# Gathers moved into the block ahead of them, a reordered table and idle matmuls in a graph and experts kernel

## The diff under test

There are three edits. POOL's first eight gathers move from the start of the ffn block into the route block, behind a new semaphore `nodes_ready`; their tiles and semaphores move into `FfnWeights`. VectorE makes `c.nodes` first and the table of experts behind it. TensorE runs idle matmuls of 512 columns on zeros: 12 in the preparation, between the transpose of tile 0 and its projection, and 14 in the route block, behind the last matmul of the list.

```diff
@@ prepare_phase, TensorE
             transpose(0, 0)
+            for _ in range(12):
+                pe.matmul(ps_e[0][:, :], c.zeros_bf[:, 0:P], c.zeros_bf[:, 0:D], start=True, stop=True)
             pe.wait_ge(values_in, 32)
             pe.wait_ge(proj_ready, 1)
 
             project(0, 0)
@@ route_phase
+        ps_idle = ps("idle", [P, D])
...
         @block.gpsimd
...
                 ins.then_inc(placed_far, 1)
+            pool.wait_ge(nodes_ready, 1)
+            for t in range(8):
+                f.gather(pool, c, x1_rows, t)
@@ route_phase, VectorE
+            dve.wait_ge(listed, 1)
+            link(dve.tensor_copy(listed_f[:, 2], ps_list[:, 0]))
+            link(dve.tensor_tensor(listed_f[:, 2], listed_f[:, 2], ps_list[:, 1], ALU.add))
+            link(dve.tensor_scalar(listed_f[:, 0], listed_f[:, 2], 0.0, float(NT * P), ALU.is_equal, ALU.mult))
+            link(dve.scalar_tensor_tensor(listed_f[:, 1], listed_f[:, 2], -1.0, listed_f[:, 0], ALU.add, ALU.add))
+            dve.tensor_copy(c.nodes[:, :], listed_f[:, 1]).then_inc(nodes_ready, 1)
             link(dve.tensor_tensor(reached[:, :, :], c.count[0:1, 0:FT].unsqueeze(2).broadcast_to([1, FT, NX]),
                                    cum[0:1, :].unsqueeze(1).broadcast_to([1, FT, NX]), ALU.is_ge))
             link(dve.tensor_reduce(expert_f[:, :], reached[:, :, :], AX_X, ALU.add))
             link(dve.tensor_scalar(expert_f[:, :], expert_f[:, :], float(NX - 1), None, ALU.min))
             link(dve.tensor_copy(c.expert[:, :], expert_f[:, :]))
-            dve.wait_ge(listed, 1)
-            link(dve.tensor_copy(listed_f[:, 2], ps_list[:, 0]))
...
-            link(dve.tensor_copy(c.nodes[:, :], listed_f[:, 1]))
@@ route_phase, TensorE
             ins.then_inc(listed, 1)
+            for _ in range(14):
+                pe.matmul(ps_idle[:, :], c.zeros_bf[:, 0:P], c.zeros_bf[:, 0:D], start=True, stop=True)
@@ ffn_phase
-        rows = sb("rows", [P, R, XROW])
+        rows, gathered = f.rows, f.gathered
...
             def gather(t):
-                if t >= R:
-                    pool.wait_ge(y_ready, t - R + 1)
-                pool.indirect_dma_start(out=rows[:, t % R], out_offset=None, in_=x1_rows,
-                                        in_offset=bass.IndirectOffsetOnAxis(ap=c.nodes[:, t:t + 1], axis=0)).then_inc(gathered[t % R], 16)
-
-            for t in range(R):
-                gather(t)
+                pool.wait_ge(y_ready, t - R + 1)
+                f.gather(pool, c, x1_rows, t)
+
@@ FfnWeights
+        self.rows = sb("ffn_rows", [P, 8, XROW])
+        self.gathered = [ctx.enter_context(nc.semaphore(f"ffn_gathered{i}")) for i in range(8)]
+
+    def gather(self, pool, c, x1_rows, t):
+        pool.indirect_dma_start(out=self.rows[:, t % 8], out_offset=None, in_=x1_rows,
+                                in_offset=bass.IndirectOffsetOnAxis(ap=c.nodes[:, t:t + 1], axis=0)).then_inc(self.gathered[t % 8], 16)
```

More of the change, by code:

```diff
@@ L1122, in _, with route_phase @@
             tiles(pe, None, NT, 4, step)
-def route_phase(nc, c, f, W1, b1, W2, b2):
+def route_phase(nc, c, f, x1_rows, W1, b1, W2, b2):
     C = 7
@@ L1161, in route_phase @@
         ps_list = ps("list", [P, 2, FT])
+        ps_idle = ps("idle", [P, D])
         ordered, chosen_ready, counted = sem("ordered"), sem("chosen_ready"), sem("counted")
-        rows_known, valued, listed = sem("rows_known"), sem("valued"), sem("listed")
+        rows_known, valued, listed, nodes_ready = sem("rows_known"), sem("valued"), sem("listed"), sem("nodes_ready")
         placed, placed_far, placed_act = sem("placed"), sem("placed_far"), sem("placed_act")
@@ L1270, in _ @@
             link(dve.tensor_copy(c.expert[:, :], expert_f[:, :]))
-            dve.wait_ge(listed, 1)
-            link(dve.tensor_copy(listed_f[:, 2], ps_list[:, 0]))
-            link(dve.tensor_tensor(listed_f[:, 2], listed_f[:, 2], ps_list[:, 1], ALU.add))
-            link(dve.tensor_scalar(listed_f[:, 0], listed_f[:, 2], 0.0, float(NT * P), ALU.is_equal, ALU.mult))
-            link(dve.scalar_tensor_tensor(listed_f[:, 1], listed_f[:, 2], -1.0, listed_f[:, 0], ALU.add, ALU.add))
-            link(dve.tensor_copy(c.nodes[:, :], listed_f[:, 1]))
         @block.tensor
@@ L1319, in ffn_phase @@
         ps_y = [ps(f"y{i}", [P, D]) for i in range(2)]
-        gathered = [sem(f"gathered{i}") for i in range(R)]
         y_out = [sem(f"y_out{i}") for i in range(2)]
@@ L1542, in gnn_ffn @@
         node_update_phase(nc, c, f, x, sums, x1_rows, Wr, br, W1, W2)
-        route_phase(nc, c, f, W1, b1, W2, b2)
+        route_phase(nc, c, f, x1_rows, W1, b1, W2, b2)
         ffn_phase(nc, c, f, x1_rows, y)
```

## What the kernel has to compute

```python
# graph layer, on feat = layernorm(x)
e = leaky_relu(el[src] + er[dst])              # el, er: attention logits, 8 heads of 64
a = softmax of e over the edges of each dst
x = x + segment_sum(feat_v[src] * a, dst)

# experts, on xf = layernorm(x)
router_logits = xf @ Wr + br
topk_logits, topk_idx = top_k(router_logits, 1)
topk_gates = softmax(topk_logits)              # over one value
for e in range(8):
    oe = relu(xf @ W1[e] + b1[e]) @ W2[e] + b2[e]      # 512 -> 256 -> 512
    out = out + where(topk_idx == e, topk_gates * oe, 0)
x = x + out
```

## The kernel as it stood

| what | before |
|---|---|
| median of 3 runs | 1748.38 us (1748.25 to 1750.87) |
| the profiled execution: its own time | 1745.64 us |
| the profiled execution: its span | 1743.7 us |
| TensorE matmul busy | 1471.7 us (84%) |
| VectorE busy | 1283.5 us (74%) |
| POOL busy | 955.7 us (55%) |
| ScalarE busy | 541.9 us (31%) |

### Its profile

How to read it: one execution, slowest core, us unless ns; L and a number is a source line. 1 busy time by engine, 2 the same in 40 slices (tenths; PEclk the granted TensorE clock), 3 DMA queues, 4 the chain that set the end, 5 groups by cost and what they waited for, 6 DMA issues and landing times. The chain is left out here.

```text
span 1743.7 us, 40516 instructions
## 1 busy us (share of the span) xinstructions
PE 1471.7 (84%) x8584; PEld 1201.8 (69%) x8585; DVE 1283.5 (74%) x3464; ACT 541.9 (31%) x2056; POOL 955.7 (55%) x1084
## 2 busy tenths in 40 slices
PE   4999939888888898888888879888886994899996
PEld 3888827667777676666676767766676994566664
DVE  6756568878878788878887878878857998455553
ACT  1321112222222222222322323233228994122221
POOL 1300047777777777777777777777740001444442
PEclk9999969999999899989999999999995555899998
DMA  5444358878888888888888888888859994333331
GB/s 190 150 134 133 126 168 238 237 236 242 247 248 244 242 248 247 241 250 254 255 253 254 252 252 254 268 257 258 255 161 322 339 327 168 112 123 122 120 116 41
DMA packets 136684, 374.15 MB, mean 215 GB/s; under 512 B 23344, under 2 KB 27442, under 8 KB 136204
## 3 DMA queue, kind: packets, MB, share of 16 engines
q0 software_dynamic: 75968, 250.03, 48.8%
q1 hardware_dynamic: 52316, 93.79, 15.8%
q10 hardware_dynamic: 8208, 28.58, 4.8%
HBM read 320.29 MB, written 54.70 MB: 215 GB/s over the span
## 5 line engine op out<-in xcount | busy, mean ns | idle before, releaser
L591 POOL DMA_INDIRECT msg_rows<-node_table,msg_index x832 | 794.7, 955 | 237.8 <-issue 225.3
L862 PE MATMUL msg_ps_sum<-msg_message,msg_hot 128*128 128x260 f32 x3328 | 834.1, 405 | 27.8 <-DVE msg_message L650 22.4
L862 PEld LDWEIGHTS msg_ps_sum<-msg_message,msg_hot 128*128 128x128 f32 x3328 | 646.2, 200 | 130.1 <-issue 32.1
L650 DVE TENSOR_TENSOR msg_message<-msg_rows,msg_ps_chain 128x2048 f32<-128x2048 f32 x208 | 473.1, 2274 | 0.0
L764 ACT COPY msg_stage<-logit 128x48 bf16 x832 | 190.6, 231 | 174.9 <-issue 103.5
L847 PEld LDWEIGHTS msg_ps_chain<-msg_stage,msg_hotT 128*128 128x128 bf16 x2496 | 87.2, 96 | 181.0 <-issue 137.1
L847 PE MATMUL msg_ps_chain<-msg_stage,msg_hotT 128*128 128x16 bf16 x2496 | 93.6, 170 | 131.4 <-ACT msg_stage L764 123.4
L632 DVE TENSOR_SCALAR msg_hot<-lane,step_dst 128x128 f32<-128x128 f32 x832 | 186.5, 294 | 0.0
L459 PE MATMUL prp_ps_v<-proj,prp_xT 128*128 128x264 f32 x784 | 185.7, 391 | 1.0 <-ACT prp_xT L390 1.0
L770 ACT ACTIVATE msg_ps_chain<-msg_z 128x32 f32<-128x32 f32 x208 | 41.7, 201 | 455.7 <-DVE msg_z L644 332.3
L459 PEld LDWEIGHTS prp_ps_v<-proj,prp_xT 128*128 128x128 f32 x784 | 147.6, 193 | 24.6 <-issue 1.1
(11 more groups left out here) (191 smaller groups left out, 1322.9 us busy)
## 6 DMA issues: line engine op xcount, KB each, us to landing
msg_dst_wide<-dst_rows ACTq DMA_DIRECT2D x52, 512.0 KB
msg_rows<-node_table,msg_index POOLq DMA_INDIRECT x832, 3.8
node_table<-prp_row SPq DMA_DIRECT2D x49, 260.0 KB, 2.1
sums<-msg_out SPq DMA_DIRECT2D x49, 260.0 KB, 3.9
upd_agg<-sums SPq DMA_DIRECT2D x49, 260.0 KB, 4.1
x_rows<-upd_row SPq DMA_DIRECT2D x49, 257.0 KB, 4.9
prp_xt<-in_x SPq DMA_DIRECT2D x48, 256.0 KB, 2.8
upd_xt<-in_x SPq DMA_DIRECT2D x48, 256.0 KB, 5.2
```

What stands on the lines that cost most here:

```text
L591: pool.indirect_dma_start(out=rows[:, r, j], out_offset=None, in_=table, in_offset=bass.IndirectOffsetOnAxis(ap=index[:, r, j:j + 1], axis ...
L650: dve.tensor_tensor(message[:, b, :, 0:D].rearrange("p g (h f) -> p g h f", h=H), rows[:, q, :, 0:D].rearrange("p g (h f) -> p g h f", h=H ...
L862: ins = pe.matmul(ps_sum[:, half * BANK:][:, bass.ds(at, SUM // 2)], hot[:, q, j], message[:, q % 2, j, half * (SUM // 2):(half + 1) * (SU ...
```

## On the chip

| what | before | after |
|---|---|---|
| median | 1748.93 us (1744.58 to 1750.87, 6 runs) | 1756.44 us (1754.14 to 1759.88, 6 runs) |
| the profiled execution: its own time | 1745.64 us | 1759.88 us |
| the profiled execution: its span | 1743.7 us | 1757.8 us |
| TensorE matmul busy | 1471.7 us | 1482.8 us |
| POOL busy | 955.7 us | 954.8 us |

The account below looks back on a forecast made before the run. The prediction took the ffn stage to be bound by TensorE, so a later start of its first tile moves the end. Its terms: 6.0 - 0.2 + 2.2 = +8.0 us, so 1756.4 us, range 1752.0 to 1759.5.

Parts of the forecast that it names:

- The main cause: Route block's exit: it holds every engine for POOL's eight gathers, 8 x 1.25 us, so POOL leaves at about 1494.2.
- The exit's own time: Between POOL's leaving and the ffn stage's first normalise: 0.5 us, so that normalise starts at 1494.7, 6.0 us later.
- What is given back in the ffn stage: Start of the ffn stage: the rows have landed by the first normalise, which gives back 0.2 us.
- The idle matmuls behind the list: Route stage's end: they end at about 1488, TensorE idles 7 us, ffn starts at half clock again; no gain.
- The preparation: First projection: twelve idle matmuls at half rate make it end 2.2 us later, or 0.4 if the clock rises sooner.

## Afterwards

### Why the prediction was right, and where its terms were off

The change moves POOL's first eight gathers ahead of the exit of the route stage's block (the place where the engines wait for one another before the next block), puts the experts' table behind the list of nodes, and adds idle matmuls in two places. 1756.4 us were predicted, with a range of 1752.0 to 1759.5, and 1756.44 were measured; the direction, the place and the main cause were right. That the number agrees to a tenth is luck. Three terms were off, and their errors cancelled in part. And the forecast put 8.0 us on 1748.38, the median of three runs, where the kernel before had 1748.93 over six and the difference was 7.5 by the medians and 9.4 by the ratio of the runs.

**The main cause: the block's exit makes the ffn stage wait for POOL's gathers. Right.** The prediction took a wait that POOL had before the change, 9.29 us ended by the exit, as a sign that the exit waits for every engine, and so put all eight issues of 1.25 us on the path. The issues fill 9.93 us, as forecast (its sum has POOL leave at 1494.2, where 1484.3 + 8 x 1.25 gives 1494.3). The ffn stage's first normalise, VectorE's first operation there, starts 14.05 us after the list is there where it had started after 4.68. With the gathers' move and the table alone, and no idle matmul, the kernel was 7.8 us slower, about the whole loss. With two gathers ahead of the exit instead of eight, the loss fell to 1.6 us. The traces show the hold for VectorE, and before the change for POOL; TensorE and ScalarE start the stage on VectorE's result, so their own hold isn't seen apart.

**The exit's own time: the step that missed.** The prediction said "with 0.5 us for the exit". It took 3.84 us from POOL's last issue to the first normalise (3.6 to 3.7 in three other traces with eight gathers inside and no copy behind them). The exit waits not only for the issues but for the landing of all that POOL's queue was given, a wait that the prediction put at nothing. With a 4.2 MB copy added that nothing waits for, the first normalise came 0.8 us after that copy's landing, 16.8 us after POOL's last issue and 13.7 us after the last gather's landing. In the whole change the last gather lands 4.1 us after its issue starts, of which 0.95 are the issue itself, and the first normalise comes 0.7 us later. Over all six traces with gathers ahead of the exit, the one with the copy included, the normalise came 0.5 to 0.8 us after the last landing. So about 3.1 of the 3.3 us that the term lacked are the landing. The Trainium skill's page Perfetto Trace Analysis, section "DMA Instruction — SWDGE (GPSIMD)", says that the profile ends such an instruction when its descriptors (the orders to the DMA engines) are made and not when the data has moved. The trace agrees: 0.95 us for the issue against 4.1 to the landing. A sum made of POOL's rows alone leaves that out. Which part of the exit waits for the landing, and whether transfers in other engines' queues are waited for in the same way, wasn't tried.

**What is given back in the ffn stage: too small.** "Gives back 0.2 us" was the prediction's figure for rows that have landed by then. From the first normalise to the end of the span the whole change took 254.3 us in both of its traces where the kernel before took 255.0: 0.8 us. In three other kernels with eight gathers inside it was 0.8 to 1.9 us. The start of the ffn stage is 9.4 and 9.2 us later in the two traces of the whole change, and nets 8.6 and 8.4, against 5.8 forecast for it.

**The idle matmuls behind the list: right in what came of them.** They were said to end some 7 us before the ffn stage, long enough for the clock to fall again. It rose to 2.4 GHz during them and fell to 1.2 GHz 4.7 us after the last; TensorE's next matmul came 12.0 us after it, as they ended sooner and the ffn stage started later than forecast. The Trainium skill's page TensorE: Matmul & The Clock Gate, Part 1, has the same two levels, with the lower after idleness. The Trainium skill's same page and part warns that the moment of the change varies from run to run. The traces agree on both: windows in which the clock stands still read 0.50 or 1.00, and from the first ffn matmul to the rise it took 6.4 and 6.0 us in the two traces of the whole change and 3.1 to 6.4 over all eight. With the gathers put back, the idle matmuls held the exit until 1492.6, the first normalise came 2.8 us later after the list than before, TensorE waited 5.3 us, and the clock fell all the same.

**The preparation: too large.** The twelve idle matmuls there were forecast to cost 2.2 us "on a TensorE-bound stage". The first projection's result came 1.4 us later in the trace of the change, 1.75 in the mean of five traces with these matmuls against three without. The stage's end came 1.9 us later in the trace of the change, 1.5 in the mean of the traces in which the clock fell near 220 us, and 0.8 in the mean of all. That fall, worth 1.7 us in the last two projections, came in all three traces without the matmuls and in only two of the five with them. Their effect on the whole kernel's time is not settled: taken out alone, they changed the median by 0.3 us and the ratio by 0.0009, which is 1.6 us.

Put together: 8.5 us for the ffn stage and 0.8 to 1.5 for the preparation make 9.3 to 10.0. The two sets of runs gave 7.5 and 8.1 us by the medians and 9.4 and 9.3 by the ratios, with intervals that reach from 6.8 to 12.1 us. The forecast had 5.8 and 2.2, 8.0 in all.

### What to carry to other kernels

Work that is issued early but in the block before its user is not early: its user pays for it at that block's exit, for a DMA issued by POOL until its data has landed. Before moving such an issue, compare the whole series up to its last landing with the wait that it is to shorten. Here even two gathers made the first normalise 1.1 us later, and no kernel that was run beat the one before. One gather alone would need some 4.3 to 4.5 us from the list to the first normalise, against 4.68 (an estimate that wasn't run: 0.3 us to its issue, 3.5 to its landing, 0.5 to 0.7 behind it). Idle matmuls cost what they delay where something waits for them, 1.4 us at the first projection here. In front of a gap they won next to nothing here: the clock fell 4.3 to 5.2 us behind the last idle one, and the real work that followed after 4.1 us in one trace, 0.3 us ahead of the fall, didn't stop it.

### What the runs showed of the hardware that was not expected

- The exit of a block waited for a 4.2 MB copy in POOL's queue that no instruction waited for: the next block's first normalise started 0.8 us after the copy's landing, 16.8 us after its issue had ended.
- TensorE's clock can fall after TensorE has gone back to work. In the preparation a wait of 2.5 to 3.2 us was followed, 0.7 to 1.3 us after the matmuls had resumed, by a fall to half clock in five of eight traces and not in three. It cost 1.7 us in the next two projections. Such a fall can hide the effect of a small change to a kernel.
